# Four attention layers on eight cores: head products with the values stationary, rows broadcast through DRAM, sign sums a head ahead

## The chip, the cores and the metric

The kernel runs on all eight cores of one Trainium2 chip, each with two of the sixteen batches and no traffic between the cores. The time is the device time of the slowest core in microseconds (us); lower is better.

## The reference, cut to what matters

Four graph-attention layers follow each other, each on the layer norm of x and each added to x. Layers 0, 2 and 3 have one map for each batch; layer 1 has H = 8 heads for each batch, and its softmax runs over all neighbours before the mask puts -9e15 in place of what is not a neighbour:

```python
h = relu(layernorm(x))                       # x: [16, 1024, 128], adj: [1024, 1024]
# layer 1, for each head hd:
hW = h @ W[hd]
e  = softmax(leaky_relu(s1[:, None] + s2[None, :], 0.2), -1)
att = where(adj > 0, e, -9e15)
x  = x + sum_hd(avg_w[hd] * sigmoid(att @ hW)) + avg_b
# layers 0, 2, 3: masked softmax, then att @ Wh (layer 2 with elu), added to x
```

## The kernel before, in words

A core works through MAPS = 22 maps of 1024 x 1024 in one order: two of layer 0, the sixteen heads of layer 1 (m = FIRST_HEAD to LAST_HEAD, i = m - FIRST_HEAD, batch 0 first), two of layer 2, two of layer 3. A map's exponentials factor, so a tile of 128 sources by 1024 targets is max(r of the target, q of the source) times the mask: one instruction on VectorE (`tile`, L546) from a row of r that stands broadcast over all partitions (`r_row`, two buffers). There are T = 8 tiles for each map, k = 0 to 7, in one buffer each: tile k of map m waits until TensorE has used tile k of map m - 1. TensorE multiplies each tile with the scaled values (`products`, L1162): the tile's 128 x 128 blocks are the stationary operand, the 128 values move. Two sets of PSUM banks take the heads in turn.

A head needs more than its products:

- Its sources' row of r: TensorE spreads a bf16 triple over the partitions (`source`, L1218), ScalarE clamps it (L947) and takes the exponential (`r_exp`, L964). `split_rows` on VectorE makes the triples once for each batch.
- Its denominators: ScalarE writes sign(r - q) for each tile (`signs`, L978), TensorE sums it over the sources (`sign_sums`, L1242, four tiles after k = 3 and four after k = 7), VectorE makes `scale` of it (first half of `finish_head`, L601 to L614).
- Its end: VectorE scales the sums and adds the term of the masked places (`off`, from `off_sums`, L1202) in eight instructions (L624), TensorE turns the result (`turn_work`, L1256), ScalarE copies it (`copy_work`, L986), TensorE multiplies with the head's weights (`project`, L1267), ScalarE takes the tanh (`tanh`, L993), GpSimd weighs it and adds it to x (`weigh`, L365 and L370). `work`, `work_t` and `z` have one buffer each.

Every engine's order is written out by hand: TensorE's in the loop over m and k at its end, VectorE's in the loop `for m in range(LAST_HEAD + 1)`, ScalarE's in the loop over the heads. In VectorE's loop head m's finish stands after tile k = 6 of head m + 1, and behind the tiles and the scaled values of a head stand at times steps for other stages: `moments(1, 1)` and `norm(1, 1)` after the tiles of i = 1, the same of (2, 0) after those of i = 10. Both wait in their middle for GpSimd's `inverse_root` (L299). Nothing but waits on semaphores orders the engines against each other. SyncE's queue only loads the inputs and stores the output.

Of the kernel before, what the change touches and what calls it, by code (L numbers as in the profile page):

```python
# [18 lines left out]
N = 1024  # L19
D = 128  # L20
# [43 lines left out]
SIGNS_AT = ((3, T - 1), (3, T - 2))  # L64
# [19 lines left out]
def head_of(m):  # L84
    return (m - FIRST_HEAD) % H

# [15 lines left out]
def gat_stack(nc, x_h, adj_t_h, w_in_h, w_out_h, a_h, avg_w_h, avg_b_h, out_h):  # L102
    with ExitStack() as ctx:
# [16 lines left out]
        sel = sb("sel", [P, H, P], BF16)  # L120
# [15 lines left out]
        r_row = sb("r_row", [P, 2, N])  # L136
        v = sb("v", [P, 2, T, V1])
        work = sb("work", [P, T, D])
        work_t = sb("work_t", [P, N])
# [12 lines left out]
        h_rest = sb("h_rest", [P, T, D])  # L152
        h_part = sb("h_part", [P, 2, T, D], FP16)
        row_rest = h_rest[0:2 * H].rearrange("p t d -> p (t d)")
        row_mid = sb("row_mid", [2 * H, N], BF16)
        row_part = sb("row_part", [96, B, N], BF16)
# [9 lines left out]
        off = sb("off", [P, B, T, D])  # L166
        w_out = off[:].rearrange("p b t d -> p (b t) d")[:, 0:W_HEADS + H, :]
# [14 lines left out]
        counts_ne_ps = ps[:, 6, 0:T]  # L182

# [38 lines left out]
        ident_zero, ident_made, sel_zero, sel_made = sem("ident_zero"), sem("ident_made"), sem("sel_zero"), sem("sel_made")  # L222
        rows_zero = sem("rows_zero")
# [3 lines left out]
        weighed, x_done = sem("weighed"), sem("x_done")  # L227
# [14 lines left out]
        hi_ready, rest_ready, mid_ready, rows_ready = sem("hi_ready"), sem("rest_ready"), sem("mid_ready"), sem("rows_ready")  # L242
# [7 lines left out]
        ne_kept, elu_exp, mid_moved, exps_ready = sem("ne_kept"), sem("elu_exp"), sem("mid_moved"), sem("exps_ready")  # L250
        off_ready, src_read, sign_ready = sem("off_ready"), sem("src_read"), sem("sign_ready")
        work_turned_read, tanh_ready = sem("work_t_ready"), sem("tanh_ready")
# [3 lines left out]
        cols_done, rows_done, off_done = sem("cols_done"), sem("rows_done"), sem("off_done")  # L256
        src_done, sign_used, work_turned, projected = sem("src_done"), sem("sign_used"), sem("work_turned"), sem("projected")
# [8 lines left out]
        def _(sp):  # L266
# [10 lines left out]
            sp.dma_start(avg_b[:], avg_b_h).then_inc(heads_loaded, 16)  # L277
            for m in (MAPS - 2, MAPS - 1):
# [11 lines left out]
        def _(pool):  # L290
# [62 lines left out]
            def add_base(b):  # L353


                pool.wait_ge(acc_read, 2 * (b + 1))
                pool.wait_ge(h_ready, 2 * (norm_index(1, b) + 1))
                pool.wait_ge(base_steps, 3)
                nc.gpsimd.tensor_tensor(x[:, b], x[:, b], base1[:].unsqueeze(2).to_broadcast([P, T, D]),
                                        ALU.add).then_inc(base_added, 1)  # L360

            def weigh(m):
                b, i = batch_of(m), m - FIRST_HEAD
                pool.wait_ge(tanh_ready, 2 * (i + 1))
                nc.gpsimd.tensor_tensor(z[:], z[:], half_w[:, head_of(m):head_of(m) + 1].unsqueeze(2)  # L365
                                        .to_broadcast([P, T, D]), ALU.mult).then_inc(weighed, 1)
                pool.wait_ge(weighed, i + 1)
                pool.wait_ge(base_added, b + 1)
                wait_for(pool, x_done, i)
                nc.gpsimd.tensor_tensor(x[:, b], x[:, b], z[:], ALU.add).then_inc(x_done, 1)  # L370
# [1056 lines left out]
```

## Time and profile before

| | |
|---|---|
| three runs | 535.31 us median, 534.64 to 537.4 us |
| profiled execution, slowest core | span 534.6 us (cores 529.5 to 534.6) |
| TensorE matmul busy | 472.5 us, 88% |
| TensorE weight load busy | 460.3 us, 86% |
| VectorE busy | 430.9 us, 81% |
| ScalarE busy | 264.1 us, 49% |
| GpSimd busy | 146.3 us, 27% |
| mean granted TensorE clock | 0.955 to 0.965 of full speed |

The span lies 0.7 us under the median of the runs. A share is an average over the stages: on the slowest core layer 0 runs to 92.6 us, the heads from there to 437.8 us, layers 2 and 3 to the end. Matmuls are pipelined, so what one costs is read from start to start, not from its mean duration.

### The profile page before, as it was taken

The page shows a single profiled execution, that of the slowest core. Times are in us where ns is not written, and L with a number is a line of the kernel's source. Part 1 is how long each engine was busy: PE and PEld are TensorE (multiplying, and loading weights), DVE is VectorE, ACT ScalarE, POOL GpSimd, SP SyncE. Part 2 cuts the span into 40 slices and gives each one's busy share as a digit, 9 for nine tenths or more (in the row PEclk, how much of TensorE's full clock was granted, in tenths as well). Part 3 has the DMA queues.
Part 4 walks back from the last instruction along what each step waited for, and adds up shares of the span by engine and source line. Part 5 has one row for each costly group of instructions (what it writes and reads, how often), then busy time and mean ns, then how long its engine had stood idle before and what let it go on. Part 6 is the DMA issues. An engine that isn't in the chain of part 4 may idle for free.

```text
span 534.6 us, 11579 instructions; the slowest of 8 cores (529.5 to 534.6 us)
## 1 busy us (share of the span) xinstructions
PE 472.5 (88%) x4952; PEld 460.3 (86%) x4952; DVE 430.9 (81%) x763; ACT 264.1 (49%) x329; POOL 146.3 (27%) x99
## 2 busy tenths in 40 slices
PE   1468868899999899999999999999999999874796
PEld 1368867699997799999999999999999998863796
DVE  1559988969899979949877978999978863977875
ACT  0441602357757286555675675776675622361200
POOL 1023370100064043030330233442032082343230
PEclk9859989899999899999999999999999999996799
DMA  4930000000000000000000000000000000000011
GB/s 113 264 126 0 1 1 1 2 2 2 0 3 1 2 1 1 1 2 2 2 1 1 2 1 1 2 1 2 2 1 1 2 2 0 1 1 1 1 40 40
DMA packets 6515, 8.49 MB, mean 16 GB/s; under 512 B 704, under 2 KB 5184, under 8 KB 6464
## 3 DMA queue, kind: packets, MB, share of 16 engines
q1 hardware_dynamic: 5776, 6.82, 4.4%
q10 hardware_dynamic: 688, 0.93, 0.6%
q8 instruction: 39, 0.64, 0.5%
q14 instruction: 12, 0.10, 0.1%
HBM read 6.70 MB, written 1.05 MB: 14 GB/s over the span
## 4 chain that ended last, share of the span: by engine, by line
PE 30%; issue 21%; DVE 12%; POOL 10%; ACT 2%; POOLq 0%; DVEq 0%
PE ps L1162 21%; DVE tiles L546 6%; POOL z L365 4%; POOL x_all L370 2%; PE ps L1267 2%; POOL addend L323 2%; PE ps L1242 2%; DVE h L485 2%; PE ps L1202 1%; POOL rstd L299 1%; PE ps L1256 1%; DVE work L624 1%; ACT sign L978 1%; PE ps L1117 1%; DVE v L523 1%
## 5 line engine op out<-in xcount | busy, mean ns | idle before, releaser
L1162 PE MATMUL ps<-v,tiles 128*128 128x128 f32 (+1 forms) x2816 | 349.1, 281 | 17.3 <-DVE tiles L546 14.0
L1162 PEld LDWEIGHTS ps<-v,tiles 128*128 128x128 f32 x2816 | 336.6, 197 | 22.6 <-DVE tiles L546 14.4
L546 DVE SCALAR_TENSOR_TENSOR tiles<-r_row,batch_cols,mask_gt 128x1024 f32<-128x1024 f32 x128 | 165.4, 1350 | 5.5 <-ACT r_row L964 3.9
L978 ACT ACTIVATE sign<-r_row,batch_cols 128x1024 bf16<-128x1024 f32 x128 | 137.6, 1137 | 7.8 <-issue 7.8
L365 POOL TENSOR_TENSOR z<-z,half_w 128x1024 f32<-128x1024 f32 x15 | 39.1, 2608 | 179.5 <-ACT z L993 179.5
L546 DVE SCALAR_TENSOR_TENSOR tiles<-r_row,q,mask_gt 128x1024 f32<-128x1024 f32 x32 | 43.5, 1395 | 2.1 <-ACT r_row L890 2.0
L986 ACT ACTIVATE work_t<-ps 128x1024 f32<-128x1024 f32 x15 | 15.4, 1025 | 49.3 <-PE ps L1256 49.3
L299 POOL TENSOR_TENSOR rstd<-var_eps,minus_half 128x8 f32<-128x8 f32 x8 | 17.6, 2201 | 78.1 <-DVE var_eps L473 71.2
L624 DVE SCALAR_TENSOR_TENSOR work<-ps,scale,off 128x128 f32<-128x128 f32 x128 | 34.6, 344 | 4.6 <-PE ps L1162 4.1
L370 POOL TENSOR_TENSOR x_all<-x_all,z 128x1024 f32<-128x1024 f32 x15 | 37.1, 2473 | 1.2
L993 ACT ACTIVATE z<-ps 128x1024 f32<-128x1024 f32 x15 | 15.4, 1025 | 40.5 <-issue 34.4
L1267 PE MATMUL ps<-w_heads,work_t 128*128 128x128 f32 x256 | 31.4, 276 | 0.3 <-ACT work_t L1002 0.3
L485 DVE TENSOR_SCALAR h<-x_all,mom,rstd 128x128 f32<-128x128 f32 x56 | 22.1, 506 | 11.8 <-POOL rstd L299 11.8
L1242 PEld LDWEIGHTS ps<-weight_part,sign 128*128 128x128 bf16 x1024 | 30.3, 96 | 1.3 <-ACT sign L978 0.9
L1242 PE MATMUL ps<-weight_part,sign 128*128 128x6 bf16 x1024 | 30.6, 165 | 0.7 <-ACT sign L978 0.7
L853 ACT ACTIVATE h_t<-ps 128x512 f32<-128x512 f32 x16 | 9.5, 595 | 42.8 <-PE ps L1099 42.7
L1267 PEld LDWEIGHTS ps<-w_heads,work_t 128*128 128x128 f32 x256 | 29.9, 192 | 0.5 <-ACT work_t L1002 0.5
L608 DVE SCALAR_TENSOR_TENSOR minus_den<-sums,totals,high 128x8 f32<-128x8 f32 x16 | 29.6, 1851 | 0.6
L947 ACT ACTIVATE r_row<-ps,clamp 128x512 f32<-128x512 f32 x30 | 20.4, 680 | 13.6 <-PE ps L1218 13.6
L458 DVE BATCH_NORM_STATS2 stats<-x_all 128x6 f32<-128x128 f32 x64 | 13.3, 277 | 13.0 <-DMA x_all<-x_in 13.0
L601 DVE TENSOR_REDUCE sums<-ps 128x16 f32<-128x48 f32 x16 | 3.3, 204 | 24.3 <-PE ps L1242 24.3
L1132 PE MATMUL ps<-ident,r_col 128*128 128x128 f32 x48 | 8.2, 326 | 15.4 <-ACT r_col L880 15.4
(128 smaller groups left out, 431.6 us busy)
## 6 DMA issues: line engine op xcount, KB each, us to landing
tiles<-adj_t_in SPq DMA_DIRECT2D x8, 512.0 KB, 12.3
x_all<-x_in SPq DMA_DIRECT2D x2, 512.0 KB, 9.9
out<-x_all SPq DMA_DIRECT2D x4, 256.0 KB, 2.4
off<-w_out_in ACTq DMA_DIRECT2D x1, 704.0 KB, 7.8
w_heads<-w_in_in SPq DMA_DIRECT2D x1, 512.0 KB, 10.5
w_wide<-w_in_in ACTq DMA_DIRECT2D x1, 192.0 KB, 7.9
a_cols<-a_in ACTq DMA_DIRECT2D x1, 11.0 KB, 8.8
avg_w<-avg_w_in SPq DMA_DIRECT2D x1, 4.0 KB, 11.5
```

Of the source, the lines that this page charges most:

```text
L299: nc.gpsimd.tensor_tensor(rstd[:], var_eps[:], minus_half[:], ALU.pow).then_inc(rstd_ready, 1)
L365: nc.gpsimd.tensor_tensor(z[:], z[:], half_w[:, head_of(m):head_of(m) + 1].unsqueeze(2) .to_broadcast([P, T, D]), ALU.mult).then_inc(weigh ...
L370: nc.gpsimd.tensor_tensor(x[:, b], x[:, b], z[:], ALU.add).then_inc(x_done, 1)
L485: last = nc.vector.tensor_scalar(h[:, b, it, :], x[:, b, it, :], mom[:, it, 0:1], rstd[:, it:it + 1], ALU.subtract, ALU.mult)
L546: nc.vector.scalar_tensor_tensor(tiles[:, k, :], r_row[:, m % 2, :], q_j, mask[:, k, :], ALU.max, ALU.mult).then_inc(tile_ready, 1)
L608: nc.vector.scalar_tensor_tensor(minus_den[:], sums[:, :, 1], totals[:, hd, 1:2], high[:], ALU.subtract, ALU.subtract).then_inc(head_den, 1)
L624: last = nc.vector.scalar_tensor_tensor(work[:, it, :], acc(m, it, 0, D), scale[:, it:it + 1], off[:, b, it, :], ALU.mult, ALU.add)
L947: nc.scalar.activation(r_row[:, m % 2, half * HALF:(half + 1) * HALF], aux_b, ACT.Relu, bias=clamp[:, b, hd:hd + 1], scale=-1.0).then_inc( ...
L978: nc.scalar.activation(sign[:, k, :], r_row[:, m % 2, :], ACT.Sign, bias=batch_cols[:, b, MINUS_Q, k, hd:hd + 1]).then_inc(sign_ready, 1)
L1162: last = nc.tensor.matmul(acc(m, it, 0, width), tiles[:, k, it * P:(it + 1) * P], v[:, m % 2, k, 0:width], start=new_bank, stop=(k == T - ...
L1242: last = nc.tensor.matmul(sums_ps[:, 6 * it:6 * it + 6], sign[:, k, it * P:(it + 1) * P], weight_part[:, b, k, hd].rearrange("p c w -> p ( ...
L1267: last = nc.tensor.matmul(aux_a[:, it // TH, (it % TH) * D:(it % TH + 1) * D], work_t[:, it * P:(it + 1) * P], w_heads[:, hd, :], start=Tr ...
```

## The change

The tile becomes the moving operand of the head products, 512 columns at a time, and the head's values the stationary one, so that a head's sums come out transposed; `turn_work` and `copy_work` go, and `work_t` is now the memory of `work`. With targets along the free dimension the scale must stand as a row: TensorE turns `scale` (one transpose of 128 x 8), ScalarE copies it to [8, 128], SyncE stores it to DRAM (4 KB) and loads it back broadcast to all 128 partitions (512 KB). The rows of r go the same way: one transpose for a batch (`turn_r`), eight small stores, one broadcast load for each head; `score_rows`, `split_rows`, `source` and `r_exp` go. VectorE finishes a head with two multiplications and two additions, 512 wide. The sign sums of a head are made while TensorE multiplies the head before it (`HEAD_SIGNS`), and `turn_scale(i)` stands after k = 1 of head i, `project(i - 1)` after k = 2 of head i. `weigh` and `add_base` move from GpSimd to VectorE; a head's finish moves to the start of VectorE's loop, two heads on. `off_sums` and `off` are transposed too (16 matmuls of 512 columns in place of 64 of 128). The steps for other stages shift by a head at most; `moments` and `norm` stay where they are.

```diff
+HEAD_SIGNS = {0: {3: 0, 7: 1}, 1: {1: 2, 4: 3, 7: 4}, 2: {1: 5, 4: 6, 7: 7}}
+HEAD_SIGNS.update({i: {3: 2 * i + 2, 7: 2 * i + 3} for i in range(3, B * H - 1)})
+SCALE_TURNS = {(1, 1): 0, (1, 6): 1, (2, 3): 2}
+SCALE_TURNS.update({(i, 1): i for i in range(3, B * H)})
+PROJECT_AT = {(1, T - 1): 0}
+PROJECT_AT.update({(i, 2): i - 1 for i in range(2, B * H)})
...
+            def load_r(i):
...
+                sp.wait_ge(r_stored[b], 16 * T)
+                sp.wait_ge(tile_ready, T * (m - 1))
+                wait_for(sp, sign_ready, T * (i - 1))
+                sp.dma_start(r_row[:, m % 2, :], r_rows_h[b, head_of(m):head_of(m) + 1, :].to_broadcast([P, N])
+                             ).then_inc(r_loaded[i % 2], 16)
...
+            def move_scale(i):
+                sp.wait_ge(scale_copied, i + 1)
+                sp.dma_start(scale_rows_h[i].rearrange("(t p) -> t p", p=P), scale_turn[:]).then_inc(scale_stored, 16)
+                sp.wait_ge(scale_stored, 16 * (i + 1))
...
+                wait_for(sp, acc_read, 2 * (FIRST_HEAD + i - 1) if i >= 2 else 0)
+                sp.dma_start(scale_row[:, i % 2, :], scale_rows_h[i:i + 1, :].to_broadcast([P, N])
+                             ).then_inc(scale_loaded[i % 2], 16)
...
+            store_r(0)
+            load_r(1)
+            load_r(2)
+            load_r(3)
+            move_scale(0)
+            move_scale(1)
+            for i in range(2, B * H):
+                if i == H - 2:
+                    store_r(1)
+                if i + 2 < B * H:
+                    load_r(i + 2)
+                move_scale(i)
...
+            def scale_head(m, half):
+                i = m - FIRST_HEAD
+                if half == 0:
+                    dve.wait_ge(scale_loaded[i % 2], 16 * (i // 2 + 1))
+                    wait_for(dve, projected, 2 * i)
...
+                    dve.wait_ge(tile_used, T * (m + 1))
...
+                nc.vector.tensor_tensor(work_t[:, cols_of], acc_t(m)[:, half, :], scale_row[:, i % 2, cols_of],
+                                        ALU.mult).then_inc(acc_read, 1)
...
+                nc.vector.tensor_tensor(work_t[:, cols_of], work_t[:, cols_of], off_t[:, b, cols_of],
+                                        ALU.add).then_inc(merged, 1)
...
+                nc.vector.scalar_tensor_tensor(x[:, b], z[:], half_w[:, hd:hd + 1], x[:, b], ALU.mult,
+                                               ALU.add).then_inc(x_done, 1)
...
+                if i == 2:
+                    weigh_sums(0)
+                if i >= 4:
+                    weigh_sums(i - 1)
+                if i >= 3:
+                    finish(m - 2)
                 for k in range(T):
...
-                    if k == T - 2 and m > FIRST_HEAD:
-                        finish(m - 1)
+                    if i == 2 and k == 4:
+                        weigh_sums(1)
+                        finish(FIRST_HEAD)
+                    if i == 3 and k == 1:
+                        weigh_sums(2)
+                        weigh(FIRST_HEAD)
...
+                    if i >= 3 and k == 5:
+                        weigh(m - 2)
...
+                if head:
+                    for half in range(targets.start // TH, targets.stop // TH):
+                        last = nc.tensor.matmul(acc_t(m)[:, half, :], v[:, m % 2, k, 0:D],
+                                                tiles[:, k, half * HALF:(half + 1) * HALF], start=(k == 0), stop=(k == T - 1))
...
+            def turn_scale(i):
+                pe.wait_ge(head_recip, 2 * i + 2)
+                wait_for(pe, scale_copied, i)
+                nc.tensor.transpose(scale_turn_ps, scale[:], ident[:]).then_inc(scale_turned, 1)
```

`weigh_sums(i)` is the first half of the old `finish_head`, which makes `scale`. ScalarE's order in a head i >= 3 is now: signs 0 to 3 of head i + 1, `copy_scale(i)`, signs 4 and 5, tanh of head i - 1, signs 6 and 7.

## Rows read from the trace of the kernel before

**Rows 1.** Stretches: length; PE, PEld, DVE, ACT, POOL busy; granted clock, DMA, GB/s.
```profile
92.60:255.60 163.00, 156.81 (x1799) 151.71 (x1799) 142.48 (x219) 94.79 (x102) 34.47 (x15) 0.98 0.01 2
255.60:274.80 19.20, 19.20 (x224) 19.10 (x220) 16.10 (x22) 12.80 (x14) 4.29 (x3) 1.00 0.01 2
...
412.20:437.80 25.60, 24.54 (x268) 24.10 (x266) 19.62 (x35) 13.14 (x15) 11.18 (x7) 1.00 0.01 2
```

**Rows 2.** Timeline of TensorE in one head: start, length, group, count.
```profile
254.76 0.94 PE L1242 MATMUL ps<-weight_part,sign 128*128 128x6 bf16 x32
255.57 2.03 PE L1162 MATMUL ps<-v,tiles 128*128 128x128 f32 x16
257.44 0.38 PE L1218 MATMUL ps<-row_part,sel 96*128 96x512 bf16 x1
257.66 1.95 PE L1162 MATMUL ps<-v,tiles 128*128 128x128 f32 x16
...
265.91 1.04 PE L1256 MATMUL ps<-ident,work 128*128 128x128 f32 x8
266.78 3.74 PE L1162 MATMUL ps<-v,tiles 128*128 128x128 f32 x32
270.35 1.95 PE L1267 MATMUL ps<-w_heads,work_t 128*128 128x128 f32 x16
272.14 1.95 PE L1162 MATMUL ps<-v,tiles 128*128 128x128 f32 x16
```

**Rows 3.** TensorE's timeline where fp32 moves 512 wide; one line's durations (min/median/max).
```profile
85.14 1.96 PE L1224 MATMUL ps<-h_t,wa_heads 128*128 128x512 f32 x4
86.94 1.28 PE L1162 MATMUL ps<-v,tiles 128*128 128x129 f32 x10
...
L1224 PE MATMUL ps<-h_t,wa_heads x4: 592/592/676, 85.1 to 86.5; 128*128 128x512 f32 x4
```

**Rows 4.** Groups of VectorE over the span: busy time, mean ns, idle before.
```profile
L546 DVE SCALAR_TENSOR_TENSOR tiles<-r_row,batch_cols,mask_gt 128x1024 f32<-128x1024 f32 x128 | 165.4, 1350 | 5.5 <-ACT r_row L964 3.9 <-PE ps L1162 1.5
L523 DVE TENSOR_TENSOR v<-h,batch_cols 128x1024 f32<-128x1024 f32 x16 | 19.5, 1218 | 0.0
L592 DVE TENSOR_TENSOR x_all<-work,x_all 128x512 f32<-128x512 f32 x4 | 2.8, 692 | 0.1
L640 DVE SCALAR_TENSOR_TENSOR x_all<-z,half_w,x_all 128x512 f32<-128x512 f32 x2 | 1.6, 806 | 0.0
```

**Rows 5.** Timeline of a finish without GpSimd beside it, and of one with it.
```profile
125.01 0.20 DVE L601 TENSOR_REDUCE sums<-ps 128x16 f32<-128x48 f32 x1
...
125.51 0.23 DVE L608 SCALAR_TENSOR_TENSOR minus_den<-sums,totals,high 128x8 f32<-128x8 f32 x1
...
126.21 2.16 DVE L624 SCALAR_TENSOR_TENSOR work<-ps,scale,off 128x128 f32<-128x128 f32 x8
...
256.28 2.40 DVE L608 SCALAR_TENSOR_TENSOR minus_den<-sums,totals,high 128x8 f32<-128x8 f32 x1
256.30 2.36 POOL L370 TENSOR_TENSOR x_all<-x_all,z 128x1024 f32<-128x1024 f32 x1
```

**Rows 6.** TensorE's timeline around an idle stretch, and the busy times just behind it.
```profile
179.47 1.09 PE L1256 MATMUL ps<-ident,work 128*128 128x128 f32 x8 [2.47 <-DVE row_part L675]
180.40 5.36 PE L1162 MATMUL ps<-v,tiles 128*128 128x128 f32 x32
...
181.00:186.00 5.00, 5.00 (x33) 5.00 (x32) 5.00 (x5) 2.78 (x3) 0.00 (x0) 0.67 0.00 0
```

**Rows 7.** Timeline of the norm of (2, 0) after the tiles of head i = 10.
```profile
321.26 1.64 DVE L458 BATCH_NORM_STATS2 stats<-x_all 128x6 f32<-128x128 f32 x8
...
325.59 2.14 DVE L485 TENSOR_SCALAR h<-x_all,mom,rstd 128x128 f32<-128x128 f32 x8 [1.81 <-POOL rstd L299]
```

**Rows 8.** DMA issues: KB each, median us from issue to landing.
```profile
out<-x_all SPq DMA_DIRECT2D x4, 256.0 KB, 2.4
...
avg_b<-avg_b_in SPq DMA_DIRECT2D x1, 0.5 KB, 12.4
```

**Rows 9.** TensorE's timeline: the sums of the masked places, 64 matmuls of 128 columns.
```profile
105.74 3.74 PE L1202 MATMUL ps<-h_part,mask_off 128*128 128x128 f16 x64
```

More of the change, by code:

```diff
@@ L1187, in score_cols @@
                 last.then_inc(cols_done, 1)
-            def score_rows(b):
-                for half in range(2):
-                    last = nc.tensor.matmul(aux_a[0:2 * H, half, :], wa_heads[:].rearrange("p c h -> p (c h)"),
-                                            h_t[:, b, half * HALF:(half + 1) * HALF], start=True, stop=True)
-                last.then_inc(rows_done, 1)
             def off_sums(b, half):
@@ L1198, in off_sums @@
                 pe.wait_ge(off_made, 1)
-                for it in range(TH * half, TH * half + TH):
-                    for jt in range(T):
-                        for part in range(2):
-                            last = nc.tensor.matmul(aux_b[:, (it % TH) * D:(it % TH + 1) * D],
-                                                    mask_off[:, jt, it * P:(it + 1) * P], h_part[:, part, jt, :],
-                                                    start=(jt == 0 and part == 0), stop=(jt == T - 1 and part == 1))
@@ L1205, in off_sums @@
-                last.then_inc(off_done, 1)
-            def source(m, half):
-                i, b, hd = m - FIRST_HEAD, batch_of(m), head_of(m)
-                if half == 1:
-                    pe.wait_ge(src_read, 2 * i + 1)
-                else:
-                    pe.wait_ge(cols_read, b + 1)
-                    pe.wait_ge(rows_ready, b + 1)
-                    pe.wait_ge(mid_moved, b + 1)
-                    pe.wait_ge(sel_made, 3)
-                    wait_for(pe, src_read, 2 * i)
-                nc.tensor.matmul(aux_b, sel[0:96, hd, :], row_part[:, b, half * HALF:(half + 1) * HALF], start=True,
-                                 stop=True).then_inc(src_done, 1)
+                for jt in range(T):
+                    for part in range(2):
+                        last = nc.tensor.matmul(aux_b, h_part[:, part, jt, :], mask_off[:, jt, half * HALF:(half + 1) * HALF],
+                                                start=(jt == 0 and part == 0), stop=(jt == T - 1 and part == 1))
@@ L1246, in sign_sums @@
                 last.then_inc(sign_used, 1)
-            def turn_work(m):
-                i = m - FIRST_HEAD
-                wait_for(pe, tanh_ready, 2 * i)
-                for it in range(T):
-                    if it % TH == 0:
-                        pe.wait_ge(acc_read, 2 * m + it // TH + 1)
-                    last = nc.tensor.transpose(aux_a[:, it // TH, (it % TH) * P:(it % TH + 1) * P], work[:, it, :], ident[:])
-                    if it % TH == TH - 1:
-                        last.then_inc(work_turned, 1)
             def project(m):
@@ new lines, in _ @@
+                        if i == 2 and k == 6:
+                            pe.wait_ge(tanh_ready, 2 * i)
+                            turn(1, 1)
+                        if i == 3 and k == 5:
+                            pe.wait_ge(scale_copied, i + 1)
+                            score_cols(1)
+                        if i == 6 and k == 2:
+                            pe.wait_ge(scale_copied, i + 1)
+                            turn_r(1)
+                        if i == H + 3 and k == 6:
+                            pe.wait_ge(tanh_ready, 2 * i)
+                            turn(2, 0)
```

432 lines of the change are left out of this document (211 added, 221 removed).

## The prediction

> **What bounds the kernel now.** I read the busy times by stretch first. Through the heads 7 to 14 (255.6 to 412.2 us) TensorE is busy for the whole of each stretch, 19.20 of 19.20 us for one head, at a granted clock of 1.00 (2.4 GHz), with VectorE at 16.10, ScalarE at 12.80 and GpSimd at 4.29 [rows 1]. So TensorE sets the pace of a head, and what leaves its queue shortens the kernel, as far as the next engine lets it. Only the stretch before head 7 has idle time of TensorE, 6.2 us of 163.0, and 1.1 of 25.6 us at the last head [rows 1].
>
> The timeline gives what a head is made of, from start to start [rows 2]. The two groups of products behind other small matmuls take 1.87 us, the six others 1.785 (3.57 for two): 14.45. Then `project` 1.79, `turn_work` 0.87, the sign sums 2 x 0.81 and `source` 2 x 0.22. The sum is 19.17, which is the stretch.
>
> **The products.** Where fp32 moves 512 wide, four instructions (two for each matmul) take 86.94 - 85.14 = 1.80 us, and the first of them is 84 ns longer than the others [rows 3]: 0.43 us each, 0.45 if the first is typical. A 128-wide one costs 1.785 / 16 = 0.112, four of them 0.446. So transposing alone brings next to nothing: 32 x 0.43 = 13.76 us in place of 14.45, at worst 32 x 0.45 = 14.4. I take 0.43, since a stream has no first instruction. The Trainium skill, "TensorE: Matmul & The Clock Gate", section "Back-to-back issue gap", puts pairs of weight load and matmul at about 81 ns for 128 columns and 131 for 512. By that ratio, an estimate from the page, a head's products would fall to 14.45 x 131 / 324 = 5.8 us; the trace disagrees, since its 512-wide fp32 instructions stand at 430 ns.
>
> **TensorE, a head.** Gone are `turn_work` (0.87) and `source` (0.44). New is `turn_scale`, one transpose of 128 columns: 0.87 / 8 = 0.11 [rows 2], or 0.22 if the next weight load isn't hidden as it isn't behind `source`; 0.13 taken. 13.76 + 0.2 (twice 0.1 behind the small matmuls) + 1.79 + 1.62 + 0.13 = 17.5 us.
>
> **VectorE, a head.** Now: eight tiles at 165.4 / 128 = 1.29, the scaled values 1.22 [rows 4], the denominators and the scaling. A step of the denominators that takes 0.23 us alone takes 2.40 when GpSimd's 2.36 us addition runs beside it [rows 5]; with `weigh` off GpSimd that wait goes, and the denominators cost 126.21 - 125.01 = 1.2. The finish grows from 2.16 [rows 5] to four 512-wide operations: 4 x 0.69 [rows 4] as isolated ones, 2.6 when they follow each other. `weigh` comes on top: 2 x 0.806 for two halves [rows 4], as one instruction near a tile's 1.29; 1.3 taken. Sum: 8 x 1.22 + 1.22 + 1.2 + 2.6 + 1.3 = 16.1, with tiles at 1.22 since the head without a wait shows 16.10 - 2.40 - 2.16 - 1.22 - 0.6 = 9.7 for eight. So VectorE stays 1.4 us under TensorE. ScalarE loses the copy and the row of r and stays far off.
>
> **The order matters more than the sums.** VectorE now closes a loop with TensorE. Let TensorE start head i at 0. It finishes k = 7 of head i - 1 at -0.8 (the sign sums follow), so VectorE's last tile of head i is made by about +0.7 (it is late from `weigh`, which stands after k = 5), the scaled values by 1.9, `weigh_sums(i)` by 3.1, the multiplications and the first addition of head i - 1 by 5.1. TensorE wants the scale at 2 x 1.72 = 3.4 for `turn_scale(i)` and the first half of head i - 1 at 5.3 for `project`. Both are met with 0.2 to 0.3 us to spare. I add 0.1 for heads where they aren't: 17.6 us, against 19.17.
>
> The row of scale is copied at 3.8 and needed at 17.6 + 2.9 = 20.5: 16.7 us for a store and a broadcast load. The row of r is loaded from 0.7 and wanted by ScalarE at 10.3, by TensorE's sign sums much later. The trace has no store to DRAM amid the work and no broadcast; its landings go from 2.4 us for 256 KB to 12.4 for a small one queued behind the inputs [rows 8]. I take 2.4 for the store and 4 for 512 KB (as the former row is the one with an idle queue): hidden. The two loads move 1 MB a head, 60 GB/s.
>
> **Stretch by stretch, on the profiled span.** First, 92.6 to 255.6 (heads 0 to 6 in the old kernel, 163.0 us). TensorE's work in the new one: seven times 13.96 of products; six projections 10.7; sixteen halves of sign sums 13.0 (head 7's are already in it); `off_sums`, 4 x 16 matmuls whose columns are those of 64 x 128, so as before near 3.6 each [rows 9], 13.8; the turn of (1, 1) and `score_cols` 2.7; small transposes 1.0. Sum 138.9. To it come waits, which I followed through the queues:
> - the tiles of head 0 wait behind VectorE's `split_weights` and the finish of map 1, as now: 3.0, and 1.3 at the lower clock;
> - `turn_scale(0)` at (1, 1) waits for `weigh_sums(0)`, which stands behind `moments(1, 1)` and `norm(1, 1)`: 2.5, and 1.5 of clock;
> - `project(0)` at (1, 7) waits for the first finish. SyncE's queue puts `load_r(3)`, which needs all signs of head 1, ahead of `move_scale(0)`, so the scale row of head 0 arrives two transfers (2.4 + 4) after them: 1.7, and 0.5 of clock;
> - heads 3, 4, 5 wait at `turn_scale` behind `relu_h`, `add_base(1)`, `read_cols`, `split_h`, `head_exponents`: 1.1, 1.9, 0.8.
>
> Together 14.3, so 153.2 us: 9.8 gained. What the clock takes comes from one row: after 2.47 us without a matmul, 32 instructions took 5.20 us to the next in place of 3.57, with a granted clock of 0.67 over five us, so partly at 1.2 GHz [rows 6]: 1.6.
>
> Second, heads 7 to 14 (156.6 us): 8 x 17.6 = 140.8, and 4.0 for a turn, the values and the source row of the first map of layer 2 (the last moved here from head 15). And one large wait: after the tiles of i = 10 VectorE does the norm of (2, 0), 325.59 + 2.14 - 321.26 = 6.5 us with 1.81 of waiting for GpSimd [rows 7]. Now VectorE is a head ahead there and nobody waits; in the new order `weigh_sums(10)` stands right behind, is done at 1.9 + 6.5 + 1.2 = 9.6, and `turn_scale(10)` wants it at 3.4. That is 6.1, and 1.8 of clock. Sum 152.7: 3.9 gained.
>
> Third, the last head up to its projection (25.6 us, of which TensorE was busy 24.5): products 13.9, transpose 0.1, `project(14)` 1.8, one tile of layer 2 1.8, `project(15)` 1.8 = 19.4, as its sign sums are done, no `turn_work` and copy stand in the chain, and VectorE's last halves end by 17.1. 6.2 gained.
>
> The rest (534.6 - 437.8 = 96.8 us) keeps its work. 9.8 + 3.9 + 6.2 = 19.9; 534.6 - 19.9 = 514.7 of span, and 0.7 more for the median: **515.4 us**.
>
> **The rivals.**
> (a) VectorE's loop sets the pace. For it: margins of 0.2 to 0.3 us. If its operations are 5% longer than I take them, or a 512-wide instruction is 0.45, a head takes 18.2 to 18.3 us: 14 heads x 0.65 = 9 us more, 524.
> (b) The waits are shorter: `turn_scale(10)` costs 5 in place of 7.9 and the early ones half of their 14.3, because TensorE catches up in what I counted twice: 505.
> (c) Loading the weights, not streaming the columns, sets the 0.112 us of an instruction now (weight loads are busy 19.10 of 19.20 us [rows 1]), and four times the columns on one load cost far less than four times. Then VectorE at 16.1 us bounds, and 15 heads gain 1.5 more: 493. The 0.43 of the 512-wide instructions is against it [rows 3]. The section of the Trainium skill quoted above says the same as this case.
> (d) Slower: the trip through DRAM. Store and load follow each other in SyncE's queue and the load of r stands in between. It decides once both together pass 16.7 us, and the gain is gone once they pass 16.7 + 19.9 / 14 = 18.1. With two landings of 12.4 [rows 8] they take 24.8: 14 x 8.1 = 113 us on top, 628. Against it: those 12.4 us were behind 5 MB of inputs, and the row with an idle queue says 2.4. By the Trainium skill, "DMA: Bandwidth & Descriptors", section "Anatomy of one DMA", an estimate for the two is 2 x 2.0 + 1.2 = 5.2 us, which would keep it hidden.
> (e) The gain goes into waits entirely, within 0.5%: TensorE's idle stretches drop it to 1.2 GHz in each head. It needs over 1.4 us more in each; margins of 0.2 don't make it.
>
> **How the numbers follow.** Forecast (507 to 521) 0.57; (a) 0.21; (b) 0.11; (c) 0.02; (d) 0.05; (e) 0.04. The likeliest gives 515.4. The range takes in (a) and the upper part of (b), 503 to 527, and leaves out (c), (d), (e) and the ends. A difference under 0.5% (2.7 us) can't be told from none here. Faster 0.91, same 0.04, slower 0.05.
>
> **What would show each step.** 512-wide products at 0.43 us from start to start; a head in the second batch at 17.5 to 17.7 with TensorE busy throughout; `minus_den` at 0.23 everywhere and VectorE near 16.1 a head; 5 to 8 us without matmuls once, before the scale transpose of head 10, with the clock down behind it; broadcasts landing in 3 to 6 us. It would be wrong if TensorE idles in each head at the scale transpose or the projection, if the broadcasts take over 10 us, or if the clock stays under 1.00 in heads 7 to 9.

## The result and the profile after

The changed kernel takes 514.24 us (median of 4 runs, 514.15 to 515.27) beside 536.2 us of the kernel before on the same chip (534.64 to 537.4): a ratio of 0.959, 95% interval 0.957 to 0.962. The profiled execution has a span of 513.5 us on its slowest core (506.5 to 513.5 over the cores, granted clock 0.943 to 0.955). The forecast was 515.4 us, and a span of 514.7. In some executions the cores of a die show a lower granted clock and take some per cent longer; such runs are left out of every time and ratio here and below.

Busy times by stretch on the slowest core of the changed kernel; columns as in [rows 1]. The stretches are the heads 0 to 6, the heads 7 to 14, the last head up to its projection, and the head between 263.30 and 280.70 alone:

```profile
86.77:239.30 152.53, 142.13 (x936) 75.15 (x937) 128.10 (x201) 78.41 (x87) 2.41 (x2) 0.99 0.17 50
239.30:394.95 155.65, 147.25 (x954) 81.78 (x951) 129.56 (x183) 81.13 (x91) 2.07 (x2) 0.97 0.17 55
394.95:414.24 19.29, 19.29 (x88) 11.53 (x85) 16.28 (x22) 1.89 (x3) 8.39 (x8) 1.00 0.08 28
...
263.30:280.70 17.40, 17.40 (x115) 9.45 (x114) 15.53 (x22) 9.60 (x10) 0.00 (x0) 1.00 0.20 62
```

A head takes 17.4 us in place of the 19.20 of [rows 1], and TensorE is still busy throughout at the full clock. Weight loads fell from 19.10 to 9.45 us of a head. But in the 155.65 us of heads 7 to 14 TensorE is busy for 147.25 only.

TensorE's timeline of one head, which answers to [rows 2]:

```profile
278.78 3.68 PE L1206 MATMUL ps<-tiles,v 128*128 128x512 f32 x8
282.30 0.27 PE L1267 MATMUL ps<-ident,scale 128*8 128x128 f32 x1
282.40 1.88 PE L1206 MATMUL ps<-tiles,v 128*128 128x512 f32 x4
284.12 1.95 PE L1307 MATMUL ps<-w_heads,work 128*128 128x128 f32 x16
285.91 1.88 PE L1206 MATMUL ps<-tiles,v 128*128 128x512 f32 x4
...
296.19 3.68 PE L1206 MATMUL ps<-tiles,v 128*128 128x512 f32 x8
```

Four instructions of 512 columns take 284.12 - 282.40 = 1.72 us, 0.43 each, as taken from [rows 3]. From head to head it is 296.19 - 278.78 = 17.41 us.

VectorE's timeline over the start of the same head, which answers to [rows 4] and [rows 5]:

```profile
281.17 0.23 DVE L634 SCALAR_TENSOR_TENSOR minus_den<-sums,totals,high 128x8 f32<-128x8 f32 x1
...
281.64 0.20 DVE L641 RECIPROCAL scale<-minus_den 128x8 f32<-128x8 f32 x1
281.75 1.28 DVE L654 TENSOR_TENSOR work<-ps,scale_row 128x512 f32<-128x512 f32 x2
...
284.15 4.96 DVE L571 SCALAR_TENSOR_TENSOR tiles<-r_row,batch_cols,mask_gt 128x1024 f32<-128x1024 f32 x4
290.43 1.28 DVE L571 SCALAR_TENSOR_TENSOR tiles<-r_row,batch_cols,mask_gt 128x1024 f32<-128x1024 f32 x1 [1.32 <-PE ps L1206]
```

`minus_den` takes 0.23 us, where one with GpSimd beside it took 2.40. The scale is ready at 281.84, and TensorE turns it at 282.30: 0.46 us of room. At the fifth tile VectorE waits 1.32 us for TensorE; over a whole head it is idle for 17.40 - 15.53 = 1.9 us.

The trip through DRAM, in SyncE's queue and in the page's list of DMA issues:

```profile
282.90 0.29 SPq L317 DMA_DIRECT2D scale_rows<-scale_turn  x1
284.22 0.33 SPq L321 DMA_DIRECT2D scale_row<-scale_rows  x1
```
```profile
scale_row<-scale_rows SPq DMA_DIRECT2D x16, 512.0 KB, 3.9
```

1.3 us for the store and 3.9 for the load, 5.2, and VectorE wants the row a head later. The estimate of 5.2 us that the prediction worked out from the Trainium skill, "DMA: Bandwidth & Descriptors", section "Anatomy of one DMA", gives the same sum, but by other halves: 2.0 for the store and 3.2 for the load. The figures of that section are for DMAs that GpSimd issues, and these are SyncE's, so the equal sum is in part luck.

The long waits of TensorE among the heads, from its timeline, and the stretch behind two of them, for the clock:

```profile
119.89 0.27 PE L1267 MATMUL ps<-ident,scale 128*8 128x128 f32 x1 [3.81 <-DVE scale L641]
...
247.38 3.40 PE L1307 MATMUL ps<-w_heads,work 128*128 128x128 f32 x16 [2.58 <-DVE work L663]
...
305.69 0.38 PE L1267 MATMUL ps<-ident,scale 128*8 128x128 f32 x1 [5.82 <-DVE scale L641]
305.86 3.56 PE L1206 MATMUL ps<-tiles,v 128*128 128x512 f32 x4
309.25 1.95 PE L1307 MATMUL ps<-w_heads,work 128*128 128x128 f32 x16
```
```profile
247.38:252.38 5.00, 5.00 (x20) 4.01 (x21) 4.05 (x4) 1.51 (x2) 0.00 (x0) 0.66 0.49 110
305.69:310.69 5.00, 5.00 (x18) 2.96 (x19) 5.00 (x7) 2.35 (x3) 0.00 (x0) 0.65 0.31 102
```
The third was forecast as 6.1 + 1.8 and is 5.82 + 1.67: the four instructions behind it take 309.25 - 305.86 = 3.39 us in place of 1.72, at a granted clock of 0.65 over five us, so partly at 1.2 GHz. The second was not forecast. VectorE waits there for the scale row of head 6 to land (2.99 us before its scaling at 245.35), and the reason stands in SyncE's queue:

```profile
230.47 3.53 SPq L313 DMA_DIRECT2D r_rows<-r_turn  x8
235.06 0.34 SPq L307 DMA_DIRECT2D r_row<-r_rows  x1
235.44 0.45 SPq L317 DMA_DIRECT2D scale_rows<-scale_turn  x1
239.94 0.34 SPq L321 DMA_DIRECT2D scale_row<-scale_rows  x1
```

ScalarE had copied head 6's scale by 226.1 us. But eight stores of the second batch's r and a load of r stand ahead of it, and those stores wait in their turn until ScalarE has copied that r, at 230.45. So the row is stored 9 us late, and from its store to its load it takes 4.5 us, not 1.3.

Two things lie outside the heads. They start at 85.5 to 89.8 us, depending on the core (median 86.7), where they started at 88.3 to 92.6 (median 90.1). And from the last projection to the end of the span it is 513.5 - 414.24 = 99.3 us, not 96.8. There VectorE has its three tiles before the last weigh (the changed kernel, then the three tiles in the kernel before):

```profile
412.27 3.67 DVE L571 SCALAR_TENSOR_TENSOR tiles<-r_row,q,mask_gt 128x1024 f32<-128x1024 f32 x3
415.86 1.41 DVE L698 SCALAR_TENSOR_TENSOR x_all<-z,half_w,x_all 128x512 f32<-128x512 f32 x2
```
```profile
434.16 3.81 DVE L546 SCALAR_TENSOR_TENSOR tiles<-r_row,q,mask_gt 128x1024 f32<-128x1024 f32 x3
```

TensorE has finished that projection at 414.24, so the weigh is 1.6 us behind it; in the kernel before, the tiles were done at 437.97 and the projection at 437.8. TensorE then waits 2.20 us before it turns h of (2, 1), where it waited 0.75, and the 16 matmuls behind take 3.34 us in place of 1.78.

### The profile page after: what moved, and what is told of

The parts are those of the page before. It is cut to its first block, busy times and chain, and to the rows that moved or that the text cites. A ratio compares the mean times of both kernels' runs of the same rounds, so it can differ in the third digit from the quotient of the medians.

```text
span 513.5 us, 7744 instructions; the slowest of 8 cores (506.5 to 513.5 us)
## 1 busy us (share of the span) xinstructions
PE 443.9 (86%) x3076; PEld 297.8 (58%) x3076; DVE 402.5 (78%) x708; ACT 213.7 (42%) x283; POOL 61.0 (12%) x62
## 3 DMA queue, kind: packets, MB, share of 16 engines
q1 hardware_dynamic: 10752, 23.21, 14.6%
## 4 chain that ended last, share of the span: by engine, by line
issue 52%; PE 30%; POOL 7%; DVE 6%; DMA 4%; ACT 1%; SPq 1%; ACTq 0%; POOLq 0%; DVEq 0%
PE ps L1206 13%; PE ps L1223 8%; DMA tiles<-adj_t_in 3%; DVE h L506 2%; POOL rstd L357 2%; POOL addend L381 2%; DMA a_cols<-a_in 2%; PE ps L1307 2%; PE ps L1175 1%; PE ps L1292 1%; PE ps L1190 1%; PE ps L1157 1%; POOL addend L393 1%; POOL addend L398 1%; DVE tiles L571 1%
## 5 line engine op out<-in xcount | busy, mean ns | idle before, releaser
L1206 PE MATMUL ps<-tiles,v 128*128 128x512 f32 x512 | 237.5, 606 | 4.3 <-DVE tiles L571 4.3
L571 DVE SCALAR_TENSOR_TENSOR tiles<-r_row,batch_cols,mask_gt 128x1024 f32<-128x1024 f32 x128 | 159.5, 1281 | 38.0 <-PE ps L1206 37.9
L1206 PEld LDWEIGHTS ps<-tiles,v 128*128 128x128 f32 x512 | 93.1, 193 | 100.3 <-issue 95.4
L1223 PE MATMUL ps<-v,tiles 128*128 128x129 f32 x768 | 99.4, 291 | 12.6 <-DVE tiles L571 9.4
L1223 PEld LDWEIGHTS ps<-v,tiles 128*128 128x128 f32 x768 | 95.8, 206 | 15.2 <-DVE tiles L571 10.5
L357 POOL TENSOR_TENSOR rstd<-var_eps,minus_half 128x8 f32<-128x8 f32 x8 | 17.4, 2181 | 199.1 <-DVE var_eps L494 184.8
L1307 PEld LDWEIGHTS ps<-w_heads,work 128*128 128x128 f32 x256 | 31.9, 199 | 12.8 <-issue 12.7
L1307 PE MATMUL ps<-w_heads,work 128*128 128x128 f32 x256 | 32.9, 284 | 4.0 <-DVE work L663 4.0
L654 DVE TENSOR_TENSOR work<-ps,scale_row 128x512 f32<-128x512 f32 x32 | 20.6, 682 | 8.8 <-DMA scale_row<-scale_rows 6.1
L663 DVE TENSOR_TENSOR work<-work,off_t 128x512 f32<-128x512 f32 x32 | 20.6, 684 | 0.2
L571 DVE SCALAR_TENSOR_TENSOR tiles<-r_row,q,mask_ne 128x1024 f32<-128x1024 f32 x16 | 19.7, 1277 | 0.9 <-ACT r_row L947 0.9
L544 DVE TENSOR_TENSOR v<-h,batch_cols 128x1024 f32<-128x1024 f32 x16 | 19.5, 1219 | 0.0
```

The source lines that it names most:

```text
L357: nc.gpsimd.tensor_tensor(rstd[:], var_eps[:], minus_half[:], ALU.pow).then_inc(rstd_ready, 1)
L544: nc.vector.tensor_tensor(v[:, par, :, 0:D], src, factor.unsqueeze(2).to_broadcast([P, T, D]), ALU.mult).then_inc(v_ready, 1)
L571: nc.vector.scalar_tensor_tensor(tiles[:, k, :], r_row[:, m % 2, :], q_j, mask[:, k, :], ALU.max, ALU.mult).then_inc(tile_ready, 1)
L654: nc.vector.tensor_tensor(work_t[:, cols_of], acc_t(m)[:, half, :], scale_row[:, i % 2, cols_of], ALU.mult).then_inc(acc_read, 1)
L663: nc.vector.tensor_tensor(work_t[:, cols_of], work_t[:, cols_of], off_t[:, b, cols_of], ALU.add).then_inc(merged, 1)
L1206: last = nc.tensor.matmul(acc_t(m)[:, half, :], v[:, m % 2, k, 0:D], tiles[:, k, half * HALF:(half + 1) * HALF], start=(k == 0), stop=(k = ...
```

## The experiments

Each kernel is the changed one with the edit shown, and its ratio is to the kernel before on the same chip; the gain or loss is read against the 514.2 us. The chips differ from experiment to experiment, so a difference of a microsecond between two of them says little. The first four undo one suspected wait each.

**The norm of (2, 0) in pieces.**

```diff
-                if m == FIRST_HEAD + H + 2:
-                    moments(2, 0)
-                    norm(2, 0)
+                if m == FIRST_HEAD + H + 1:
+                    row_stats(2, 0, 0)
+                if m == FIRST_HEAD + H + 2:
+                    row_stats(2, 0, 1)
+                if m == FIRST_HEAD + H + 3:
+                    row_moments(2, 0)
+                if m == FIRST_HEAD + H + 4:
+                    norm(2, 0)
...
```

> The norm of (2, 0), which in the changed kernel stands in one piece after the tiles of i = 10, is cut into four: its two halves of the row statistics after the tiles of i = 9 and 10, the moments after those of i = 11, the scaling after those of i = 12; TensorE's turn of (2, 0) moves from head 11 to head 12. Theory (one piece of 6.5 us stands before weigh_sums(10) on VectorE, and each single piece of 1 to 2 us fits into the slack of a head, 17.4 - 16.1 = 1.3 us): the 5.82 us without matmuls before the scale transpose of head 10 and the 1.67 us of the four products behind it at the lower clock go, and the pieces cost 1 us in sum: 514.2 - 6.5 = 507.7 us. Rival 1 (VectorE has no slack for the pieces, since its place in the loop and not its sum counts): each piece shows as a wait of its own length less 0.3, 1.0 + 1.0 + 0.6 + 1.8, so only some 2 us are gained: 512. Rival 2 (the wait is made up elsewhere, since the cores' later heads catch up): 514.

508.98 us, ratio 0.949 (0.947 to 0.951): 5.3 gained, of 6.5 expected by the theory and 2 by its first rival. The wait before head 10 is gone; the largest piece, 2.14 us of `norm`, leaves one before head 12's transpose (timeline of TensorE):

```profile
335.10 0.27 PE L1272 MATMUL ps<-ident,scale 128*8 128x128 f32 x1 [1.49 <-DVE scale L641]
```

So the pieces of up to 0.9 us are free and the one of 2.1 costs 1.5.

**The first sums first.**

```diff
-                if i == 2:
-                    weigh_sums(0)
...
                 if m == FIRST_HEAD + 1:
+                    weigh_sums(0)
                     moments(1, 1)
```

> VectorE makes weigh_sums(0) before and not after the moments and the norm of (1, 1). Theory: turn_scale(0) then comes without its wait of 3.81 us and without the 1.8 us that the clock took behind it; project(0), 1.44 us late by the scale row of head 0 behind the load of r of head 3 in SyncE's queue, keeps that wait and may get up to 1 us more, as the norm now stands ahead of the first finish: 514.2 - 4.6 = 509.6 us. Rival (the norm is only moved in front of the next thing that TensorE wants, the finish of head 0): project(0) waits for what turn_scale(0) waited for, 513 to 514.

508.98 us, ratio 0.950 (0.948 to 0.952): 5.3 gained. On the slowest core the wait before the first transpose is 0.81 us in place of 3.81, and part of it is back before the first projection, whose waits are 0.5 to 2.9 us over the cores, where they were at most 1.9:

```profile
126.58 0.27 PE L1266 MATMUL ps<-ident,scale 128*8 128x128 f32 x1 [0.81 <-DVE scale L641]
126.69 1.88 PE L1205 MATMUL ps<-tiles,v 128*128 128x512 f32 x4
131.49 3.43 PE L1306 MATMUL ps<-w_heads,work 128*128 128x128 f32 x16 [2.91 <-DVE work L663]
```

**SyncE's order.**

```diff
-            load_r(3)
             move_scale(0)
+            load_r(3)
...
                 if i == H - 2:
+                    move_scale(i)
                     store_r(1)
+                    load_r(i + 2)
+                    continue
```

> SyncE's queue moves the scale row of head 6 before the eight stores of r of the second batch and the load of r of head 8, and the scale row of head 0 before the load of r of head 3; nothing else. Theory (the row of head 6 is late because it stands behind 3.5 us of stores and a load that waits): on the slowest core the wait of 2.58 us before the projection of head 6 goes, with 1.6 us of clock behind it, and the 1.44 us before the projection of head 0; other cores have less of the first. Median of the slowest core's time 514.2 - 3 = 511. Rival 1 (head 6's row is late by the slow landing of a DMA amid others, not by its place): no change of that wait, only head 0's goes, 513. Rival 2 (the loads of r now come late and ScalarE's signs with them): 514 or above.

512.97 us (three runs), ratio 0.956 (0.953 to 0.960). The waits of over 0.1 us before the projections of heads 0 and 6 are gone on all eight cores, where up to 1.90 and 2.58 us stood; in the queue the store of head 6's scale row now comes first and takes 1.2 us:

```profile
227.92 0.28 SPq L317 DMA_DIRECT2D scale_rows<-scale_turn  x1
229.16 0.33 SPq L321 DMA_DIRECT2D scale_row<-scale_rows  x1
```

The cause is shown by the waits. The gain in the time, 1.3 us, lies within its interval.

**The order behind the last head.**

```diff
-            for k in range(EARLY_SOURCES, T - 1):
-                tile(l2_a, k)
+            tile(l2_a, EARLY_SOURCES)
             weigh_last(0)
             weigh_last(1)
             moments(2, 1)
-            tile(l2_a, T - 1)
+            tile(l2_a, EARLY_SOURCES + 1)
+            tile(l2_a, EARLY_SOURCES + 2)
             norm(2, 1)
+            tile(l2_a, T - 1)
```

> Behind the last head VectorE makes one tile of the first map of layer 2 in place of three before the last weigh and the moments of (2, 1); two follow while GpSimd makes the inverse root, and the eighth after the norm. Theory (the stretch from the last projection to the end is 2.4 us longer than in the kernel before because three tiles, 3.67 us, now stand exposed before the last weigh): TensorE's idle time before the turn of (2, 1) falls from 2.20 us to about 0.6, and the 16 matmuls behind run at the full clock: 514.2 - 2.4 = 511.8 us. Rival (the tail is longer for another reason, as an exposed inverse root of GpSimd): under 0.5 us, 514.

511.17 us, ratio 0.954 (0.951 to 0.957): 3.1 gained. TensorE waits 0.74 us before the turn of (2, 1) (2.20 in the changed kernel), and the 16 matmuls behind run at the full clock:

```profile
419.62 0.63 PE L1158 MATMUL ps<-ident,h 128*128 128x128 f32 x4 [0.74 <-DVE h L506]
...
421.05 1.95 PE L1224 MATMUL ps<-v,tiles 128*128 128x129 f32 x16
```

**All of them**, with the norms cut finer:

```diff
+                    if i == H + 3 and k == 3:
+                        row_moments(2, 0)
...
+                if m == FIRST_HEAD + H + 3:
+                    norm_half(2, 0, 0)
+                if m == FIRST_HEAD + H + 4:
+                    norm_half(2, 0, 1)
...
                         finish(FIRST_HEAD)
+                        norm(1, 1)
```

> All moves together: the norm of (2, 0) in five pieces (row statistics in two after the tiles of i = 9 and 10, moments amid the tiles of i = 11, the scaling in halves after the tiles of i = 11 and 12), weigh_sums(0) before the moments of (1, 1) and the norm of (1, 1) after the first finish, the scale rows of heads 0 and 6 first in SyncE's queue, and the new order behind the last head. Theory (each wait has its own cause, so the gains add): from the single runs 5.3 + 5.3 + 1.5 + 3.0 = 15.1 us, and 1.5 more since the pieces no longer leave a wait before head 12's transpose: 514.2 - 16.6 = 497.6. Rival (they hide in one another, TensorE catches up with VectorE behind each wait): 503 to 505.

498.57 us (497.95 to 500.11), ratio 0.932 (0.929 to 0.934): 15.7 us under the changed kernel (14.6 by the two ratios), 6.8% under the kernel before, the fastest here. The gains add: the single runs make 5.3 + 5.3 + 1.3 + 3.1 = 15.0. TensorE's longest waits in the heads 8 to 14 are now of this size:

```profile
310.31 0.27 PE L1285 MATMUL ps<-ident,scale 128*8 128x128 f32 x1 [0.46 <-DVE scale L652]
```

**The earlier start.** GpSimd fills the two unused tables again, in layer 0:

```diff
...
             inverse_root(0, 1)
+            nc.gpsimd.memset(row_part[:], 0.0)
+            nc.gpsimd.memset(sel[:], 0.0).then_inc(sel_zero, 1)
+            pool.wait_ge(sel_zero, 1)
+            for part in range(3):
+                nc.gpsimd.affine_select(out=sel[:], in_=sel[:], compare_op=ALU.not_equal, fill=1.0,
+                                        base=-32 * part, pattern=[[-1, H], [0, P]],
+                                        channel_multiplier=1).then_inc(sel_made, 1)
+                pool.wait_ge(sel_made, part + 1)
```

> GpSimd writes the selector table and the row parts in layer 0 as in the kernel before (a memset of 96 x 2 x 1024, one of 128 x 8 x 128, three passes over the latter, all bf16), though nobody reads them. Theory (the heads start 3.4 us earlier in the changed kernel because these 6.5 us of GpSimd slow VectorE's norm of (0, 1), 5.64 us there against 8 x 0.3): the heads start 3.4 us later, 514.2 + 3.4 = 517.6 us. Rival (the earlier start comes from VectorE's missing row work or from ScalarE's shorter layer 0): no change, 514.2.

517.7 us, ratio 0.966 (0.962 to 0.970): 3.5 lost, as expected. The heads start at a median of 90.0 us over the cores, in the kernel before at 90.1. VectorE's norm of (0, 1) in the kernel before, in the changed kernel, and in this one:

```profile
39.25 5.64 DVE L485 TENSOR_SCALAR h<-x_all,mom,rstd 128x128 f32<-128x128 f32 x8 [1.59 <-POOL rstd L299]
```
```profile
36.93 2.14 DVE L506 TENSOR_SCALAR h<-x_all,mom,rstd 128x128 f32<-128x128 f32 x8 [1.59 <-POOL rstd L357]
```
```profile
36.39 6.78 DVE L517 TENSOR_SCALAR h<-x_all,mom,rstd 128x128 f32<-128x128 f32 x8 [2.00 <-POOL rstd L360]
```

**Weigh on GpSimd again**, two instructions for each head but the last:

```diff
+            def weigh(m):
+                b, i = batch_of(m), m - FIRST_HEAD
+                pool.wait_ge(tanh_ready, 2 * (i + 1))
+                nc.gpsimd.tensor_tensor(z[:], z[:], half_w[:, head_of(m):head_of(m) + 1].unsqueeze(2)
+                                        .to_broadcast([P, T, D]), ALU.mult).then_inc(weighed, 1)
...
-                    if i >= 3 and k == 5:
-                        weigh(m - 2)
...
```

> The two instructions of weigh are GpSimd's again for all heads but the last, with everything else as in the changed kernel. Theory (they run beside VectorE's tiles, 7.5 to 12 us into a head, not beside the small steps of the denominators): VectorE has 14.3 us in a head instead of 15.5, TensorE's 17.4 stay the bound: 514.2 within 2. Rival 1 (the small steps or tiles of VectorE take 2.2 us more beside GpSimd's additions, as in the kernel before, and the room of 0.46 us in the loop is gone): 1 us or more in each of 13 heads, 527 and above. Rival 2 (with 1.28 us less between the sixth tile and the scale, the waits for the scale transposes of heads 3 to 5 and 10 shrink by up to 1.2 us each): 510.

518.04 us, ratio 0.968 (0.966 to 0.969): 3.8 lost: more than the theory's 2, far less than the 13 of its first rival, and no gain as its second had it. GpSimd's additions now lie beside tiles, which pay (groups of VectorE over the span, this kernel and then the changed one):

```profile
L589 DVE SCALAR_TENSOR_TENSOR tiles<-r_row,batch_cols,mask_gt 128x1024 f32<-128x1024 f32 x128 | 201.3, 1629 | 11.3 <-PE ps L1211 11.2
```
```profile
L571 DVE SCALAR_TENSOR_TENSOR tiles<-r_row,batch_cols,mask_gt 128x1024 f32<-128x1024 f32 x128 | 159.5, 1281 | 38.0 <-PE ps L1206 37.9
```

1629 - 1281 = 0.35 us more for each tile, 2.8 for a head, where `weigh` takes 1.28 on VectorE. So although `weigh` has left VectorE's loop, TensorE waits longer before the transposes of heads 3, 5 and 10: 1.26, 1.25 and 6.61 us in place of 0.67, 0.47 and 5.82.

**How much VectorE has in reserve.** The same spare instruction at two places:

```diff
...
                 if i >= 4:
+                    nc.vector.tensor_tensor(spare[:], off_t[:, 0], off_t[:, 0], ALU.mult)
                     weigh_sums(i - 1)
```

> VectorE gets one more instruction of 1.22 us (128x1024, to a tile nobody reads) ahead of weigh_sums in the heads 4 to 15. Two theories of what VectorE's reserve is: by the sum of a head, 15.5 + 1.2 = 16.7 us against 17.4, the instruction costs nothing, 514.2. By its place in the loop (rival a of the prediction): the scale of head 9 is ready at 281.84 and TensorE wants to turn it at 282.30, 0.46 us of room, so turn_scale waits 0.75 us in each of twelve heads: 12 x 0.75 = 9 us more, 523, with up to 5 on top where the clock falls behind the waits.

```diff
...
+                    if i >= 4 and k == 3:
+                        nc.vector.tensor_tensor(spare[:], off_t[:, 0], off_t[:, 0], ALU.mult)
```

> The same instruction of 1.22 us in the heads 4 to 15, but behind VectorE's fourth tile, where VectorE waits 1.3 us for TensorE to be done with the tile before. By both theories nothing: 514.2 within 1. If VectorE has less reserve there than its idle times say: 0.1 to 0.5 us in each head, 516 to 520.

Ahead of the sums: ratio 0.979 (0.974 to 0.984) from two runs, which is 0.979 x 535.6 = 524 us, 10 lost. Amid the tiles: 512.51 us, ratio 0.957 (0.954 to 0.961), nothing lost. In the first TensorE waits longer before eleven of the twelve scale transposes behind it (those of heads 3 to 14, except head 6's), 0.4 to 1.2 us each and 8.5 in sum, and VectorE still waits at the fifth tile (timelines of TensorE and of VectorE):

```profile
267.34 0.27 PE L1269 MATMUL ps<-ident,scale 128*8 128x128 f32 x1 [0.68 <-DVE scale L642]
...
285.62 0.27 PE L1269 MATMUL ps<-ident,scale 128*8 128x128 f32 x1 [0.57 <-DVE scale L642]
```
```profile
275.61 1.29 DVE L572 SCALAR_TENSOR_TENSOR tiles<-r_row,batch_cols,mask_gt 128x1024 f32<-128x1024 f32 x1 [1.15 <-PE ps L1208]
```

So VectorE's reserve is 1.9 us by the sum and 0.46 in the loop from the last tiles to the scale.

**The length of the trip.** The scale row is loaded three times, and in a second kernel five times (4 for 2), in the heads 8 to 14:

```diff
...
+                for extra in range(2 if H <= i < B * H - 1 else 0):
+                    sp.dma_start(scale_row[:, i % 2, :], scale_rows_h[i:i + 1, :].to_broadcast([P, N])).then_inc(again, 16)
+                    sp.wait_ge(again, 16 * (2 * (i - H) + extra + 1))
```

> In the heads 8 to 14 the scale row is loaded three times, one load waiting for the other, where the changed kernel loads it once. In head 9 of the changed kernel the trip takes 5.4 us (store issued at 282.90, load at 284.22, 3.9 to land), and VectorE wants the row only 17.4 us after the scaling at 281.75. Theory (the trip is hidden as long as store and loads stay under 16 to 17 us): 5.4 + 2 x 4.3 = 14.0, nothing changes, 514.2 within 1. Rival (the transfers take bandwidth or queue time from the loads of r, or the room is smaller than 14 us): each of seven heads waits, 1 us or more each, with the clock down behind: 525 and above.

> As the kernel with three loads, but five in the heads 8 to 14. Theory (the trip sets the pace once it passes 16.7 us, rival d of the prediction): 5.4 + 4 x 4.3 = 22.6 us, 5.9 more than there is room for, so each of seven heads takes 23.3 in place of 17.4 us, and the waits stand before the projection behind VectorE's scaling: 514.2 + 7 x 5.9 = 555 us, up to 567 if the clock costs 1.7 in each head on top. Rival (the room is larger, since scale rows have two buffers and a late one only shifts the next): 520 to 530.

Three loads: 512.84 us, ratio 0.957 (0.953 to 0.961), nothing lost with a trip of 14 us. Five loads: 537.3 us (eight runs), ratio 1.003 (1.000 to 1.005): the point is there, but 23 us are lost and not 41. SyncE's queue on core 0, the fastest of this kernel, then TensorE's timeline:

```profile
344.26 0.29 SPq L318 DMA_DIRECT2D scale_rows<-scale_turn  x1
346.90 12.20 SPq L323 DMA_DIRECT2D scale_row<-scale_rows  x4
362.40 0.32 SPq L325 DMA_DIRECT2D scale_row<-scale_rows  x1
...
366.03 0.28 SPq L318 DMA_DIRECT2D scale_rows<-scale_turn  x1
```
```profile
348.10 2.24 PE L1311 MATMUL ps<-w_heads,work 128*128 128x128 f32 x14 [2.45 <-DVE work L667]
...
368.54 2.02 PE L1311 MATMUL ps<-w_heads,work 128*128 128x128 f32 x16 [1.12 <-DVE work L667]
```

The row has landed when VectorE scales, at 366.50. So the trip is 366.5 - 344.26 = 22.2 us, 5.5 over the predicted room of 16.7, but the projections stand 368.54 - 348.10 = 20.4 us apart, 3.0 over the 17.4. The store of the next row (366.03) goes out before TensorE waits for this one (368.54): what a head waits is no longer in the next head's way, so about half of the excess is paid. On core 3, the slowest, the wait comes in every second head only (5.56 and 5.22 us, projections 43.4 us apart over two heads), which is again half.

**TensorE's work put back**, in the heads 8 to 12:

```diff
+                        if H <= i < H + 5 and k == 5:
+                            pe.wait_ge(scale_copied, i + 1)
+                            for _ in range(12):
+                                nc.tensor.transpose(ps[:, 6, 0:P], h[:, 1, 0, :], ident[:])
```

> TensorE gets back, in the heads 8 to 12 of the changed kernel and behind the sixth source tile, as much as the change took out of its queue in turn_work and source: twelve transposes of 128x128 to a place nobody reads, 12 x 0.11 = 1.31 us a head. Theory (TensorE bounds a head, and what leaves its queue shortens the kernel one for one): the five heads take 18.7 in place of 17.4 us, 514.2 + 6.5 = 520.7; at most 1.3 of it is hidden in the wait of head 10 (519.4), since VectorE gets the time too. Rival (the head was shortened by VectorE's and GpSimd's relief, and TensorE has idle time that the profile's busy share hides): 516 or less.

520.85 us (three runs), ratio 0.973 (0.969 to 0.977): 6.6 lost by the times and 7.3 by the ratios, where 6.5 were expected. The twelve lengthen a head by their own time, and a head takes 282.47 - 263.75 = 18.72 us; the wait before head 10's transpose hides 0.14 of it (5.68 in place of 5.82):

```profile
263.75 1.88 PE L1206 MATMUL ps<-tiles,v 128*128 128x512 f32 x4
...
273.29 1.47 PE L1387 MATMUL ps<-ident,h 128*128 128x128 f32 x12
274.60 3.60 PE L1206 MATMUL ps<-tiles,v 128*128 128x512 f32 x8
...
282.47 1.88 PE L1206 MATMUL ps<-tiles,v 128*128 128x512 f32 x4
```

## Why the prediction was right, and where it missed

The total came within 1.2 us, and that is luck: three of its terms were off and cancelled, -5.8 at the start of the heads, +3.0 in the second stretch, +2.5 behind the last head, with -0.8 in the others. The mechanism of a head is what was right.

- **TensorE bounds a head, and its queue is what counts**: right. 17.41 us against 17.5 to 17.6. The run with twelve transposes put back lost about their own time.
- **0.43 us for 512 columns**: right, against the 131 ns from which the prediction's estimate by the Trainium skill, "TensorE: Matmul & The Clock Gate", section "Back-to-back issue gap", was made. Rival (c) is out. The products of a head cost 17.41 - 1.79 - 1.62 - 0.11 = 13.9 us, so transposing alone saves 0.6 us of 1.8; the other 1.2 are `turn_work` and `source`, less the new transpose.
- **VectorE's sum and loop**: right in kind. 15.5 us a head in place of 16.1, 0.46 us of room in place of 0.2 to 0.3. Rival (a)'s mechanism exists: 1.22 us more in the loop cost 10 us, the same 1.22 us amid the tiles nothing. Its condition did not hold.
- **First stretch**: 152.5 us against 153.2. The waits sum up right, but not one by one. Tiles of head 0: 1.80 + 0.65 + 1.84 = 4.3, as forecast. The first transpose: 3.81, and 1.8 of clock behind it, against 4.0 in all. The first projection: 1.44 on this core against 2.2. Heads 3, 4, 5: 0.67, 1.52, 0.47 against 1.1, 1.9, 0.8.
- **Second stretch**: missed by 3.0 (155.7 against 152.7). The one wait that was forecast came as forecast. The step that failed is "8 x 17.6 + 4.0 and one large wait": I had followed SyncE's queue for head 0, where a load of r stands before the scale row, and not for head 6, where `store_r(1)` does. On the slowest core that costs 2.58 us and 1.7 of clock; on three cores nothing. The heads themselves gave 8 x 0.2 = 1.6 back.
- **Last head**: 19.3 against 19.4.
- **"The rest keeps its work"**: missed. Its work is the same, but not its cover. The shorter last head ends its projection 1.6 us before VectorE has its three tiles done, where they had ended together. TensorE's wait behind is 1.45 us longer, and the 16 matmuls after it 1.56. The new order took 1.46 us of the wait and the lower clock behind it away and gained 3.1.
- **The start at 92.6**: missed twice. The slowest core before (core 4) was the latest to start by 2.5 us over the median, and I took its 92.6 as the start on the slowest core after, too. That is a draw among cores and no step of the kernel. And 3.4 us were gained in layer 0: with `source` its selector table went from GpSimd, and with it 6.5 us beside VectorE's norm. I had read [rows 5] as a matter of the denominators alone. The run with the tables put back lost 3.5.
- **(d), the trip through DRAM**: its point was right, with 14 us hidden and 22 not. Its price of the whole excess for each head was wrong by a factor of two.
- **(b), shorter waits, and (e), the gain eaten**: neither. The 7.9 us of head 10 came nearly whole, and the clock stayed at 1.00 where no wait stood.

## What to carry to other kernels

When the bounding engine gets faster, follow each queue again past each moved step, the store queue at every batch change too, and ask at the end of the shortened stretch which work had hidden behind it: here re-orderings worth 15.7 us were left beside a gain of 22. An engine's reserve is not its idle time: measure the room in the loop that it closes (0.46 us here, with 1.9 idle in a head). And what GpSimd stops doing speeds up VectorE, wherever the two had met.

## What the runs showed of the hardware

VectorE pays for GpSimd's neighbourhood even in plain instructions. The 6.5 us of bf16 fills and selects on GpSimd made eight 128x128 fp32 instructions 6.78 us long in place of 2.14. Two fp32 instructions of 128x1024 there made VectorE's eight tiles 0.35 us longer each on average. The Trainium skill, "SBUF — State Buffer", section "SBUF: two separate sides", says that VectorE and GpSimd share one pair of ports, which certain instructions of VectorE (those in a two-port mode, or with two inputs in SBUF) and GpSimd's hold for a whole instruction while the other blocks; the direction of both rows agrees.

A 4 KB store to DRAM takes 1.2 to 1.3 us before the load that waits for it may follow (282.90 to 284.22, 227.92 to 229.16), 2.6 us where a 512 KB load had gone out two microseconds before it (344.26 to 346.90, with five loads), and 4.5 us right behind eight others and a 512 KB load (235.44 to 239.94).
